# Channel-ordered convolution outputs, read back in three transfers a tile

## The diff under test

The columns of the filter matrices, and so the partitions of a result, are ordered (channel, 8 vertical phases, 4 horizontal phases) where they were (vertical phase, channel, horizontal phase). A channel's 4096 results then stand in one run of 16 KB in `convolved`, so `YN` is loaded in one transfer with one row of 16 KB a channel, where it took four transfers, one for each channel of a group, with eight rows of 2 KB a channel. A tile is loaded in three pieces: packs 0 to 3 at the tile's pack 6, packs 4 and 5 at pack 7, packs 6 and 7 at pack 1 of the next tile. Before, there were two pieces of four packs, at pack 6 and at pack 1 of the next tile, with the last tile's second half cut in two and shared by the queues of ScalarE and SyncE. Now ScalarE's queue alone loads `YN`. The adds come one pack earlier (after the build of pack 4 of the next tile), and the statistics of the third tile are measured over two packs as for the other tiles, where they were measured after the last build.

```diff
-ADD_AT, MEASURE_AT = 5, 6
+ADD_AT, MEASURE_AT = 4, 6
-Y_HALF = PPT // 2
-Y_FIRST, Y_SECOND = PPT - 2, PPT + 1
+Y_PIECES = 3
+Y_PARTS = ((PPT - 2, 0, PPT // 2), (PPT - 1, PPT // 2, PPT - 2), (PPT + 1, PPT - 2, PPT))
...
-        def y_in_place(p0, p1, g):
-            return bass.AP(YN, (p0 * PC + g) * HW, [[GC * HW, (p1 - p0) * PACK], [HW // SV, SV], [1, HW // SV]])
+        def y_in_place(p0, p1):
+            return bass.AP(YN, p0 * PC * HW, [[HW, (p1 - p0) * PC], [1, HW]])
...
-        def y_stored(t, p0, p1, g):
-            return bass.AP(YD, (t * P + p0 * PC) * HW + g * SH * PIX,
-                           [[P * PIX, (p1 - p0) * PACK], [GC * SH * PIX, SV], [1, SH * PIX]])
+        def y_stored(t, p0, p1):
+            return bass.AP(YD, (t * P + p0 * PC) * HW, [[HW, (p1 - p0) * PC], [1, HW]])
...
-                for s in range(Y_RING):
-                    sp.wait_ge(y_out[s], (i + 1) * PACKS // Y_RING * 16)
-                    apart(sp)
-                for g in range(GC // 2, GC):
-                    sp.dma_start(y_in_place(PPT - 2, PPT, g), y_stored(CT - 1, PPT - 2, PPT, g)).then_inc(y_in, 16)
...
-                    for g in groups:
-                        act.dma_start(y_in_place(p0, p1, g), y_stored(t, p0, p1, g)).then_inc(y_in, 16)
+                    act.dma_start(y_in_place(p0, p1), y_stored(t, p0, p1)).then_inc(y_in, 16)
...
-                        fetch_y(tile_at(k, Y_FIRST), 0, Y_HALF, range(GC))
-                    if tile_at(k, Y_SECOND) is not None:
-                        fetch_y(tile_at(k, Y_SECOND), Y_HALF, PPT, range(GC))
-                    if k == PACKS - 1:
-                        fetch_y(CT - 1, Y_HALF, PPT - 2, range(GC))
+                    for at, p0, p1 in Y_PARTS:
+                        if tile_at(k, at) is not None:
...
+                            fetch_y(tile_at(k, at), p0, p1)
...
-                fetch_y(CT - 1, PPT - 2, PPT, range(GC // 2))
+                fetch_y(CT - 1, PPT - 2, PPT)
...
-            ch.after(v.tensor_copy(GSEL[:, :].rearrange("p (j g i) -> p j g i", g=GC, i=SH),
-                                   MC4.unsqueeze(1).unsqueeze(3).to_broadcast([P, SV, GC, SH])))
+            ch.after(v.tensor_copy(GSEL[:, :].rearrange("p (g q) -> p g q", g=GC),
+                                   MC4.unsqueeze(2).to_broadcast([P, GC, PHASES])))
...
-                            bass.AP(into, g * PHASES * tp + t_at + g * SH,
-                                    [[tp, PHASES], [TOEP, PACK], [ROWS * GC * SH, 2 * FB], [GC * SH, ROWS], [1, SH]]),
+                            bass.AP(into, g * PHASES * tp + t_at + g * PHASES,
+                                    [[tp, PHASES], [P, PACK * 2 * FB * EB], [1, PHASES]]),
...
-                        if n >= MEASURE_AT and t < CT - 1:
+                        if n >= MEASURE_AT:
                             measure_x1(t - 1, range((n - MEASURE_AT) * 4, (n - MEASURE_AT) * 4 + 4))
-                        if n == PPT - 1 and t == CT - 1:
-                            measure_x1(t - 1, range(CHUNKS))
```

More of the change, by code:

```diff
@@ L424, in filters_stored @@
             return bass.AP(FRD, (k * PC + g) * SREC, [[COPY, HALF * SH], [GC * SREC, packs * PACK], [1, BAND]])
-        def y_in_place(p0, p1, g):
-            return bass.AP(YN, (p0 * PC + g) * HW, [[GC * HW, (p1 - p0) * PACK], [HW // SV, SV], [1, HW // SV]])
+        def y_in_place(p0, p1):
+            return bass.AP(YN, p0 * PC * HW, [[HW, (p1 - p0) * PC], [1, HW]])
         def y_landed(i, t):
-            return (i * (2 * CT + 1) + 2 * t + 2 + (t == CT - 1)) * GC * 16
-        def y_stored(t, p0, p1, g):
-            return bass.AP(YD, (t * P + p0 * PC) * HW + g * SH * PIX,
-                           [[P * PIX, (p1 - p0) * PACK], [GC * SH * PIX, SV], [1, SH * PIX]])
+            return (i * CT + t + 1) * Y_PIECES * 16
+        def y_stored(t, p0, p1):
+            return bass.AP(YD, (t * P + p0 * PC) * HW, [[HW, (p1 - p0) * PC], [1, HW]])
         def uses(ring, k, of=PACKS):
@@ L914, in image, with fetch_y @@
                         act.dma_start(filters_in_slot(0, 1, g, h), filters_stored(0, 1, g)).then_inc(raw_first, 16)
-                def fetch_y(t, p0, p1, groups):
+                def fetch_y(t, p0, p1):
                     for s in range(Y_RING):
@@ L938, in image @@
                                   YS[:, s, :].rearrange("p (g n) -> p g n", g=PACK)).then_inc(y_out[s], 16)
[L939 to L943, removed]
-                        fetch_y(tile_at(k, Y_FIRST), 0, Y_HALF, range(GC))
-                    if tile_at(k, Y_SECOND) is not None:
-                        fetch_y(tile_at(k, Y_SECOND), Y_HALF, PPT, range(GC))
-                    if k == PACKS - 1:
-                        fetch_y(CT - 1, Y_HALF, PPT - 2, range(GC))
+                    for at, p0, p1 in Y_PARTS:
+                        if tile_at(k, at) is not None:
+                            if k < PPT and i == 0:
+                                act.wait_ge(cw_stored, 16)
+                                apart(act)
+                            if p0 == 0:
+                                act.wait_ge(x1_added, (i * CT + tile_at(k, at) + 1) * ADDS)
+                            fetch_y(tile_at(k, at), p0, p1)
                     if tile_at(k, VAR_AT - 1) is not None:
```

## What the kernel has to compute

```python
# layer 0, with x as (b, c, h, w) and q = group_norm(x)
key = softmax(einsum('bchw,oc->bohw', q, K_w) + K_b, over the 4096 pixels)
filters = einsum('bcn,bnk->bck', q, key).reshape(b, c, 7, 7)
filters = conv1(relu(layer_norm(conv0(filters)) * ln_w + ln_b))
x = x + conv2d(q, filters, groups=b * c, padding=3)
# layer 1, with q = group_norm(x)
A, Bm, Vm = WA q + bA, softmax(WB q + bB), softmax(WV q + bV)
x = x + WR ((A Bm^T) Vm) + bR
```

## The kernel as it stood

| | before |
|---|---|
| median of 3 runs | 915.09 us (908.37 to 918.79) |
| the profiled execution's own time | 911.23 us |
| its span on the slowest core | 909.1 us (cores 891.8 to 909.1) |
| busy: PE, DVE, ACT, POOL | 627.7, 625.1, 387.2, 332.4 us |
| the chain that ended last | PE 37%, DVE 24%, DMA 17%, ACT 9%, issue 5% |
| of that, DMA `YN` from `convolved` | 4% of the span |
| of that, DMA `convolved` from `YS` | 3% of the span |
| ScalarE's DMA queue (q10) | 43360 packets, 33.28 MB, 15.2% of 16 engines |

### One profiled run, no edit

How to read it: one execution, slowest core, us unless ns; L and a number is a source line. 1 busy time by engine, 2 the same in 40 slices (tenths; PEclk the granted TensorE clock), 3 DMA queues, 4 the chain that set the end, 5 groups by cost and what they waited for, 6 DMA issues and landing times.

```text
span 909.1 us, 19767 instructions; the slowest of 8 cores (891.8 to 909.1 us)
## 1 busy us (share of the span) xinstructions
PE 627.7 (69%) x8044; PEld 522.2 (57%) x8044; DVE 625.1 (69%) x1047; ACT 387.2 (43%) x825; POOL 332.4 (37%) x253
## 2 busy tenths in 40 slices
PE   0233765778868962399987576598785875179988
PEld 0233765778868961266643376598685874146643
DVE  4767664545869797769868755454879797774457
ACT  1874530211232445376588743122222355186530
POOL 2657550003025548432266405000307355552210
PEclk9956886988988986689989988699998997579999
DMA  8735316989793932886049993699895854000017
GB/s 277 267 142 188 125 41 170 232 196 195 178 249 95 239 89 64 337 264 234 1 124 314 329 312 122 181 239 263 208 232 146 196 128 115 0 1 1 1 73 297
DMA packets 133626, 155.96 MB, mean 172 GB/s; under 512 B 42912, under 2 KB 108960, under 8 KB 127904
## 3 DMA queue, kind: packets, MB, share of 16 engines
q1 hardware_dynamic: 90176, 121.42, 44.4%
q10 hardware_dynamic: 43360, 33.28, 15.2%
HBM read 83.37 MB, written 71.30 MB: 170 GB/s over the span
## 4 chain that ended last, share of the span: by engine, by line
PE 37%; DVE 24%; DMA 17%; ACT 9%; issue 5%; POOL 3%; ACTq 3%; SPq 2%; DVEq 0%; POOLq 0%
PE bank L1600 13%; PE bank L1626 12%; DVE TW L1290 5%; DMA YN<-convolved 4%; PE bank L1672 4%; DMA XS<-normalized 3%; DVE N L1290 3%; DVE X L1301 3%; DMA convolved<-YS 3%; PE bank L1525 3%; ACT N L845 3%; DVE ST L1131 3%; DVE N L1091 2%; DMA out<-RAW 2%; PE bank L1544 2%
## 5 line engine op out<-in xcount | busy, mean ns | idle before, releaser
L1600 PE MATMUL bank<-XS,TW 128*128 128x120 f16 (+1 forms) x2304 | 159.7, 240 | 77.1 <-DVE TW L1290 48.5
L1600 PEld LDWEIGHTS bank<-XS,TW 128*128 128x128 f16 x2304 | 154.9, 109 | 80.6 <-issue 50.3
L933 ACT ACTIVATE YS<-bank,SCM 128x128 f32<-128x128 f32 x256 | 72.9, 367 | 246.8 <-PE bank L1600 203.4
L1600 PE MATMUL bank<-XS,N 128*128 128x120 f16 (+1 forms) x2304 | 138.9, 223 | 12.1 <-DVE N L1290 8.0
L1626 PE MATMUL bank<-N 128*128 128x384 f16 x768 | 144.2, 342 | 3.5 <-DVE N L1100 2.9
L1600 PEld LDWEIGHTS bank<-XS,N 128*128 128x128 f16 x2304 | 134.8, 100 | 13.3 <-issue 11.4
L694 POOL TENSOR_TENSOR X<-X,YN 128x1024 f32<-128x1024 f32 x10 | 38.9, 3906 | 232.1 <-DMA YN<-convolved 232.1
L1626 PEld LDWEIGHTS bank<-N 128*128 128x128 f16 x768 | 78.3, 102 | 53.2 <-issue 9.9
L1290 DVE COPY TW<-RAW 32x1536 f16<-32x1536 f16 x88 | 60.8, 691 | 56.5 <-PE bank L1600 41.5
L822 ACT ACTIVATE N<-X,NRM 128x512 f16<-128x512 f32 x64 | 80.8, 1305 | 34.2 <-DMA convolved<-YS 13.6
L1131 DVE BATCH_NORM_STATS2 ST<-X 128x6 f32<-128x512 f32 x128 | 80.2, 679 | 13.6 <-POOL X L694 8.0
(11 more groups left out here) (144 smaller groups left out, 1081.0 us busy)
## 6 DMA issues: line engine op xcount, KB each, us to landing
XS<-normalized SPq DMA_DIRECT2D x64, 288.0 KB, 5.4
X<-x SPq DMA_DIRECT2D x16, 1024.0 KB, 17.7
convolved<-YS ACTq DMA_DIRECT2D x64, 256.0 KB, 5.4
YN<-convolved ACTq DMA_DIRECT2D x56, 256.0 KB
RAW<-filters SPq DMA_DIRECT2D x160, 60.0 KB, 4.7
normalized<-N SPq DMA_DIRECT2D x4, 2304.0 KB, 8.4
normalized<-N SPq DMA_DIRECT2D x8, 1152.0 KB, 17.6
layer<-X SPq DMA_DIRECT2D x4, 2048.0 KB, 15.8
```

The source lines that it names most:

```text
L933: act.activation(YS[:, s, at], bank[k % B_RING][:, at], ACT.Copy, scale=SCM[:, n:n + 1]).then_inc(ys_ready, 1)
L1600: mm = pe.matmul(o, lhs, rhs, start=(n == 0 and wl == 0 and xl == 0), stop=(n == len(blocks) - 1 and wl == 1))
```

## Measured

Slower: a run takes 1.8% more time than it did.

The changed kernel is slower: 931.63 us (median of 4 runs, 924.74 to 942.12) against 912.04 us for the kernel before (the three runs of the table above and a fourth); the ratio is 1.018 (95% interval 1.0125 to 1.0235). In some executions the cores of one die show a lower granted clock and the time is longer: medians here are over all runs, ratios leave such runs out, and where the profiled execution was one (adds early, two pieces) its sums are taken over the other die, cores 0 to 3. The profiled execution took 930.12 us. Its slowest core is core 7, with a span of 928.0 us; the mean span of the 8 cores went from 898.9 to 917.0 us.

What follows compares the result with a forecast made beforehand. In the convolution no engine is full: TensorE waits for VectorE's matrices and image phases. About 4 and 2.5 us make 6.5 an image, 13 for two; 915 less 13 is 902, given as 903 us (80% 890 to 917).

Steps and rivals of the forecast that it cites:

- The step that failed most: First tile's add: the piece still issued there is half as large and one transfer, so it lands near 212 us.
- its 4 us an image: First tile's add in each image: starts some 8 us earlier, beside TensorE's wait for image phases; about 4 us an image.
- A half-sized piece: Load for the first tile's add: 15 us from first issue to landing fall to about 7.
- The term behind the last pack: ScalarE ahead of the root: one issue in place of four brings the chain forward by about 2.5 us an image.
- The rival that the prediction named: Earlier add waits for its load, 16 KB rows hold up phase loads: 927 us; slower by over 1% had chance 0.13.

## Review

### Why the prediction was wrong

The prediction was 903 us (890 to 917) and faster; the kernel took 931.63 us against 912.04, a ratio of 1.018.

**The main cause is the new order of loads and adds, and the time goes into TensorE's waits for the image phases.** They rose from 22.1 to 41.2 us a core, and the two convolution stages together from 359.0 to 379.1 us, while TensorE's waits for VectorE's matrices hardly changed (58.3 and 59.4 us). With the loads, adds and the third tile's statistics put back to the old order, and the channel order, the 16 KB rows and the single queue kept, the kernel took 911.48 us, a ratio of 0.998 (0.990 to 1.006), and the waits for the phases were 25.5 us. So the order is the cause, and the rows, the layout and the queue are not. TensorE's clock is not it either: the mean granted clock was 0.858 in the changed kernel and 0.854 with the old order put back.

The order has two parts, and each was tried alone: the third piece with the adds put back to pack 5 of the next tile, and the early add with the two pieces of before. All columns but the first have the new channel order, 16 KB rows and one queue:

```
us a core, mean of cores 0 to 3           before  old order  third piece  early add  both, the
                                                  put back   alone        alone      changed kernel
TensorE waits for image phases              23.5     25.4       34.9        30.2       40.1
issue to landing, phases of pack 2           8.7      9.1       12.7         9.0       12.6
TensorE waits for VectorE's matrices        58.9     52.8       56.8        66.5       60.0
VectorE's adds wait for YN                   7.5      4.9        0.0        21.8        1.9
the two convolution stages                 361.0    352.9      372.0       373.4       378.0
```

Either part alone makes the stages some 20 us longer than the old order, both together 25 us. The third piece makes the phases late. The early add without the third piece waits for its load, and TensorE waits for VectorE behind it; with the third piece it hardly waits, and the phases pay. The waits for the phases add up: 9.5 to 9.9 us for the third piece, 4.8 to 5.2 us for the early add.

How the two share the loss in time is known only roughly. The ratio was 1.004 (0.9995 to 1.008) with the third piece alone and 1.0145 (1.0065 to 1.0225) with the early add alone, which makes the early add the larger; the plain means of the runs behind these ratios lie nearer together, 0.7% and 1.3% above the kernel before on the same chip, and so do the mean spans of the cores, 7.0 and 10.9 us longer (6.4 us shorter with the old order). The third tile's statistics stood in their new place in both, and were not tried alone. Ahead of packs 6 and 7 of the last tile, where they would hold up a matrix, TensorE stood 6.7 and 2.8 us with them there, and 5.9 us with the old order, so little of the loss shows there.

**The step that failed most: the third piece was counted only where it helps.** The prediction counted what the third piece takes from the load at pack 1 and put at nothing what it brings forward to pack 7. There 512 KB follow within about 4 us on the 1 MB of pack 6, and the phases for pack 2 of the next tile are issued behind both. They landed 12.6 us after their issue in place of 8.7 us, and TensorE stood 5.4 us ahead of that pack, from 1.2; on the slowest core a load of phases took 16.5 us and TensorE stood 10.16 us. Over six tiles that is 25 us more; ahead of packs 4 to 7 the stands shrank by 9 us. The rest, 16 us, is most of the 20 us that the two stages lost.

**The early add did not bring its 4 us an image.** The prediction held that the first tile's add would start 8 us sooner, beside a time in which TensorE waits for the image phases anyway. On the slowest core it began at 222.80 us, where it had begun at 220.27 on the slowest core of the kernel before. And the wait that was to hide it moved. In the kernel before, TensorE stood 4.9 us for phases ahead of pack 4 of the second tile, in the mean over cores and images (on the slowest core the matrices of packs 4 and 5 were built by then); in the changed kernel it stands 7.2 us for them ahead of pack 2, where VectorE has no add to do, and 0.5 us ahead of pack 4. The add behind the build of pack 4 now holds up the matrix of pack 5 (4.0 us over the last three tiles, from 0.2), where the later add had held up those of packs 6 and 7 (4.9 us, now 1.6). VectorE's share of TensorE's waits was moved and not made less. With three pieces the early add also lengthens the stand ahead of pack 2, from 4.3 to 5.4 us, though the phases land as long after their issue with the late add (12.5 us) as with the early one (12.6): ahead of packs 6, 7 and 0 TensorE stands 2.9 us less, and so it comes to pack 2 sooner. This last link is read from the sums and was not tried by itself.

**A half-sized piece did not land in half the time.** From first issue to landing the prediction took 7 us for 512 KB in place of 15 for 1 MB. In the first tile it took 12.0 us on the slowest core. In the same place, pack 1 of the next tile, 512 KB took 9.5 us in the mean over cores, images and three tiles, where 1 MB in 16 KB rows with the old order took 10.8 us. The page of the changed kernel has the median of all pieces, wherever they are issued (KB each, us to landing):

```profile
YN<-convolved ACTq DMA_DIRECT2D x8, 1024.0 KB, 10.9
YN<-convolved ACTq DMA_DIRECT2D x16, 512.0 KB, 10.8
```

The 16 engines had no room: from the first tile's issue to its landing their busy share (packets counted where they start, so it can pass 1) was 1.05 in the kernel before (205.0 to 220.3 us) and 1.03 in the changed one (203.6 to 215.6 us), on the slowest cores. The adds' wait for `YN` did fall, from 7.0 to 2.4 us a core, but TensorE's waits for VectorE did not fall with it.

**The term behind the last pack was right in size.** The prediction took 2.5 us an image from ScalarE's fewer issues ahead of the root. The root came 2.7 and 1.4 us nearer to the last pack's end.

**The rival that the prediction named was near in time and right in half of its reason.** It gave 927 us for an add that waits for its load and for 16 KB rows that hold up the phases. The phases were held up, but not by the rows' size: with rows of 2 KB in the same order the kernel was no faster (938.47 us, ratio 1.030, 1.014 to 1.045), and the kernel before with the new order alone, 2 KB rows and the old layout, took 950.97 us. And the adds' wait did not grow. So the nearness of its number is in part luck.

### What to carry to other kernels

Ahead of moving a piece of work, look at what the other engines do at its old and its new place: a wait there may be what hides it, and the wait can move too. Where 16 DMA engines are nearly full, a load that is brought forward is paid by the transfers issued behind it, and cutting a load in two does not halve the time to its landing. A rate that changes strongly in the trace is a suspect and no cause: rows of 16 KB cut the neighbour's rate from about 67 to about 23 rows a microsecond in a kernel that lost no time by it.

### What the runs showed of the hardware

A row of 16 KB loaded to `YN` (64 or 32 partitions a transfer) took 1.17 us of a DMA engine in the mean, a row of 2 KB 0.147 us, so both moved about 14 bytes a nanosecond, and the loads of `YN` cost as much engine time in both kernels (73.0 us of all 16 engines before, 74.6 after). Rows of 16 KB on SyncE's queue took 0.69 us in the mean; what makes the difference was not tried. In microseconds in which the large rows took more than half of the engines, SyncE's small rows finished at about 22 to 38 a microsecond in place of 67. The Trainium skill, "DMA: Bandwidth & Descriptors", section "Queues, rings and completion order", says that an engine takes turns between queues a whole packet at a time; those rates agree with it. With the old order put back the neighbour was as slow (23 a microsecond), and the kernel lost no time (ratio 0.998).

VectorE's four copies of a build took 2.3 us alone and 6.9 to 7.4 us where GpSimd's add ran beside them. And a pack of 72 matmuls behind a long stand is slow: 6.34 us behind a stand of 10.16, with a granted clock of 0.64 in that stretch (208.91 to 215.25 us), where packs without a stand took 4.20 us at a granted clock of 1.00 (184.5 to 193 us). TensorE's busy time on the slowest core rose from 627.7 to 632.4 us for the same matmuls.
